# Fourier layer: spectral mixing with four frequencies per matmul, and the diagonal picked by columns of the identity

### What does this kernel compute?

```python
xf = jnp.fft.rfft2(x)
w1c = w1[..., 0] + 1j * w1[..., 1]
w2c = w2[..., 0] + 1j * w2[..., 1]
out_ft = jnp.zeros((B, O, H, W // 2 + 1), jnp.complex64)
out_ft = out_ft.at[:, :, :m1, :m2].set(jnp.einsum('bixy,ioxy->boxy', xf[:, :, :m1, :m2], w1c))
out_ft = out_ft.at[:, :, H - m1:, :m2].set(jnp.einsum('bixy,ioxy->boxy', xf[:, :, H - m1:, :m2], w2c))
x_fno = jnp.fft.irfft2(out_ft, s=(H, W))
cr, ci = _cft2d(x, m1 // 4, m2 // 4, L_SEG, M_CHEB)
flat = jnp.stack([cr, ci], axis=-1).reshape(B, -1)
h = jax.nn.gelu(flat @ lin1_w + lin1_b, approximate=False)
corr = h @ lin2_w + lin2_b
return x_fno + corr[:, :, None, None]
```

### What was edited?

Four column frequencies (`YQ`) go into the stationary operand, which now has 32 columns (8 of each group: real and imaginary part of four frequencies), and the weights of the same four frequencies are moved, 128 columns. One matmul yields all 4 x 4 pairs of them, of which only the four on the diagonal are wanted. The two halves of the row frequencies go to a bank each, without adding. Both banks are copied whole to `mixes`; then 8 matmuls with every fourth column of the identity as stationary operand, and the wanted columns of `mixes` moved, bring the diagonal to 64 partitions of PSUM, and VectorE and ScalarE copy it to `ot`. The transform back contracts over 64 partitions instead of 128. The weights are laid out by the host in the order of use, and the memsets of `zst` and `ot` are gone.

```diff
+YQ = 4
+YG = KY // YQ
 ZM = 2 * NG
+ZQ = ZM * YQ
...
-        self.loads = [(self.wts[C * g:C * g + C, half * h:half * h + half, :, :].rearrange("i o k y -> i o (k y)"),
-                       d[("w1", "w2")[g // 2]][:, half * h:half * h + half, GX * (g % 2):GX * (g % 2) + GX, :, :].rearrange("i o k y r -> i o (k y r)")) for g in range(NG) for h in range(2)]
+        self.loads = [(self.wts[:, k, :, :, :].rearrange("p r g n -> p (r g n)"), d["spectral"][:, k, :]) for k in range(GX)]
...
-            nc.gpsimd.memset(zst[:, :, :, :, :], 0.0).then_inc(zeroed, 1)
-            nc.gpsimd.memset(ot[:, :, :], 0.0).then_inc(zeroed, 1)
...
-            pe.wait_ge(staged, 4)
-            for y in range(KY):
-                for h in range(2):
+            for h in range(2):
+                pe.wait_ge(staged, 2 * h + 2)
+                for y in range(YG):
                     for part in range(2):
                         for c in range(KH):
                             k = KH * h + c
-                            mm = nc.tensor.matmul(mps[c // 2][C * c:C * c + 2 * ZM, C * y:C * y + C], zst[:, part, k, y, :], wts[:, :, k, 2 * y + part],
-                                                  start=(h == 0 and part == 0), stop=(h == 1 and part == 1))
-            mm.then_inc(mixed, 1)
+                            mm = nc.tensor.matmul(mps[h][C * c:C * c + ZQ, YQ * C * y:YQ * C * (y + 1)], zst[:, part, k, y, :], wts[:, k, part, y, :],
+                                                  start=(part == 0), stop=(part == 1))
+                mm.then_inc(mixed, 1)
...
-            pe.wait_ge(ot_ready, KH)
+            pe.wait_ge(mixes_ready, 2)
+            for y in range(YQ):
+                for h in range(2):
+                    mm = nc.tensor.matmul(pps[y // 2][C * h:C * h + C, YG * C * (y % 2):YG * C * (y % 2 + 1)], ident[:, y::YQ], mixes[:, h, :, y, :], start=True, stop=True)
+                if y % 2:
+                    mm.then_inc(picked, 1)
+
+            pe.wait_ge(ot_ready, 2)
             for h in range(2):
                 for y in range(KY // 2):
                     for q in range(Q):
-                        mm = nc.tensor.matmul(gps[h][C * q:C * q + C, 2 * QROWS * y:2 * QROWS * y + 2 * QROWS], ot[:, KY // 2 * h + y, :], ih[:, q, :], start=True, stop=True)
+                        mm = nc.tensor.matmul(gps[h][C * q:C * q + C, 2 * QROWS * y:2 * QROWS * y + 2 * QROWS], ot[:, y % YQ, (KY // 2 * h + y) // YQ, :], ih[0:2 * C, q, :], start=True, stop=True)
...
             dve.wait_ge(mixed, 1)
-            for c in range(2):
-                nc.vector.tensor_copy(ot[C * c:C * c + 2 * ZM, :, :].rearrange("p y c -> p (y c)"), mps[0][C * c:C * c + 2 * ZM, :]).then_inc(ot_ready, 1)
+            nc.vector.tensor_copy(mixes[:, 0, :, :, :].rearrange("p g y c -> p (g y c)"), mps[0][:, :]).then_inc(mixes_ready, 1)
+            dve.wait_ge(picked, 1)
+            nc.vector.tensor_copy(ot[:, 0:2, :, :].rearrange("p y g c -> p (y g c)"), pps[0][0:2 * C, 0:2 * YG * C]).then_inc(ot_ready, 1)
...
-            act.wait_ge(mixed, 1)
-            for c in range(2, KH):
-                nc.scalar.copy(ot[C * c:C * c + 2 * ZM, :, :].rearrange("p y c -> p (y c)"), mps[1][C * c:C * c + 2 * ZM, :]).then_inc(ot_ready, 1)
+            act.wait_ge(mixed, 2)
+            nc.scalar.copy(mixes[:, 1, :, :, :].rearrange("p g y c -> p (g y c)"), mps[1][:, :]).then_inc(mixes_ready, 1)
+            act.wait_ge(picked, 2)
+            nc.scalar.copy(ot[:, 2:4, :, :].rearrange("p y g c -> p (y g c)"), pps[1][0:2 * C, 0:2 * YG * C]).then_inc(ot_ready, 1)
```

More of the change, by code:

```diff
@@ L1460, in __init__ @@
         cut = Cut(ctx.enter_context(nc.sbuf_tensor("fw_memory", [P, C * GX * KY * 2 + JG * HIDN + C + 2], F)))
-        self.wts = cut.take(P, C, GX, KY * 2)
+        self.wts = cut.take(P, GX, 2, YG, YQ * C)
         self.l1w = cut.take(P, JG, HIDN)
         self.l2w, self.b1s, self.b2s = cut.take(HIDN, C), cut.take(HIDN, 1), cut.take(P, 1)
-        half = C // 2
-        self.loads = [(self.wts[C * g:C * g + C, half * h:half * h + half, :, :].rearrange("i o k y -> i o (k y)"),
-                       d[("w1", "w2")[g // 2]][:, half * h:half * h + half, GX * (g % 2):GX * (g % 2) + GX, :, :].rearrange("i o k y r -> i o (k y r)")) for g in range(NG) for h in range(2)]
+        self.loads = [(self.wts[:, k, :, :, :].rearrange("p r g n -> p (r g n)"), d["spectral"][:, k, :]) for k in range(GX)]
         self.loads += [(self.l1w[C * g:C * g + C, :, :], d["lin1"].rearrange("(c j) n -> c j n", c=C)[:, JG * g:JG * g + JG, :]) for g in range(M1)]
@@ L1483, in __init__ @@
         self.fh, self.fw, self.cw = cut.take(H, FH), cut.take(W, 2, 2 * KY), cut.take(W, 2, 2 * M2)
-        self.ih, self.iw = cut.take(P, Q, 2 * QROWS), cut.take(P, HROWS, W)
+        self.ih, self.iw = cut.take(2 * C, Q, 2 * QROWS), cut.take(P, HROWS, W)
         self.group, self.one = cut.take(P, NG), cut.take(P, JG)
@@ L1517, in stage_fourier @@
         ysb = sb("ysb", [W, FH, C])
-        z = sb("z", [P, GX, KY, 2])
-        zr = sb("zr", [P, GX, KY, 2])
-        zst = sb("zst", [P, 2, GX, KY, 2 * ZM])
+        z = sb("z", [P, GX, YG, 2, YQ])
+        zr = sb("zr", [P, GX, YG, 2, YQ])
+        zst = sb("zst", [P, 2, GX, YG, ZQ])
         flat = sb("flat", [P, JG])
@@ L1524, in stage_fourier @@
         corr = sb("corr", [P, 1])
-        ot = sb("ot", [P, KY, C])
+        mixes = sb("mixes", [P, 2, YG, YQ, C])
+        ot = sb("ot", [2 * C, YQ, YG, C])
         g = sb("g", [P, QROWS, KY, 2])
@@ L1531, in stage_fourier @@
         y_done, y_dve, y_act, z_done, z_step = sem("y_done"), sem("y_dve"), sem("y_act"), sem("z_done"), sem("z_step")
-        zeroed, staged, mixed, ot_ready = sem("zeroed"), sem("staged"), sem("mixed"), sem("ot_ready")
+        staged, mixed, mixes_ready, picked, ot_ready = sem("staged"), sem("mixed"), sem("mixes_ready"), sem("picked"), sem("ot_ready")
         flat_ready, h_done, h_ready, c_done, c_ready = sem("flat_ready"), sem("h_done"), sem("h_ready"), sem("c_done"), sem("c_ready")
@@ L1535, in stage_fourier @@
         block = ctx.enter_context(nc.Block())
-        yps, zps, fps, mps, hps, cps = bank[0:NYB], bank[5:7], bank[0], (bank[1], bank[4]), bank[2], bank[3]
+        yps, zps, fps, mps, hps, cps, pps = bank[0:NYB], bank[5:7], bank[0], (bank[1], bank[4]), bank[2], bank[3], bank[5:7]
         gps, tps, rps = bank[0:2], bank[2:4], bank[4:6]
@@ L1645, in _ @@
                 ks = slice(KH * h, KH * h + KH)
-                modes = zps[h][:, 0:2 * KY * KH].rearrange("p (k y r) -> p k y r", k=KH, r=2)
                 dve.wait_ge(z_done, h + 2)
-                nc.vector.tensor_scalar(z[:, ks, :, :], modes, norm.rstd, None, ALU.mult).then_inc(z_step, 1)
+                nc.vector.tensor_scalar(z[:, ks, :, :, :].rearrange("p k g r y -> p (k g r y)"), zps[h][:, 0:2 * KY * KH], norm.rstd, None, ALU.mult).then_inc(z_step, 1)
                 if h == 0:
                     dve.wait_ge(z_step, 4)
-                    nc.vector.tensor_scalar(z[:, 0, 0, 0:1], zps[0][:, 0:1], shift[:, 0:1], norm.rstd, ALU.subtract, ALU.mult).then_inc(z_step, 1)
+                    nc.vector.tensor_scalar(z[:, 0, 0, 0, 0:1], zps[0][:, 0:1], shift[:, 0:1], norm.rstd, ALU.subtract, ALU.mult).then_inc(z_step, 1)
                 dve.wait_ge(z_step, 5 + 3 * h)
[L1653 to L1656, removed]
+                spread = lambda t: t[:, ks, :, :, :].rearrange("p k g r y -> p (k g) (r y)").unsqueeze(2).broadcast_to([P, KH * YG, NG, 2 * YQ])
+                at_group = group[:, :].unsqueeze(1).unsqueeze(3).broadcast_to([P, KH * YG, NG, 2 * YQ])
+                to = lambda part: zst[:, part, ks, :, :].rearrange("p k g (n m) -> p (k g) n m", n=NG)
                 nc.vector.tensor_tensor(to(0), spread(z), at_group, ALU.mult).then_inc(staged, 1)
-                nc.vector.tensor_scalar(zr[:, ks, :, 0], z[:, ks, :, 1], -1.0, None, ALU.mult).then_inc(z_step, 1)
-                nc.vector.tensor_copy(zr[:, ks, :, 1], z[:, ks, :, 0]).then_inc(z_step, 1)
+                nc.vector.tensor_scalar(zr[:, ks, :, 0, :], z[:, ks, :, 1, :], -1.0, None, ALU.mult).then_inc(z_step, 1)
+                nc.vector.tensor_copy(zr[:, ks, :, 1, :], z[:, ks, :, 0, :]).then_inc(z_step, 1)
                 dve.wait_ge(z_step, 7 + 3 * h)
@@ L1689, in _ @@
             nc.scalar.activation(hb[:, :], hps[:, 0:1], ACT.Gelu, bias=b1s).then_inc(h_ready, 1)
-            act.wait_ge(zeroed, 2)
-            act.wait_ge(mixed, 1)
-            for c in range(2, KH):
-                nc.scalar.copy(ot[C * c:C * c + 2 * ZM, :, :].rearrange("p y c -> p (y c)"), mps[1][C * c:C * c + 2 * ZM, :]).then_inc(ot_ready, 1)
+            act.wait_ge(mixed, 2)
+            nc.scalar.copy(mixes[:, 1, :, :, :].rearrange("p g y c -> p (g y c)"), mps[1][:, :]).then_inc(mixes_ready, 1)
+            act.wait_ge(picked, 2)
+            nc.scalar.copy(ot[:, 2:4, :, :].rearrange("p y g c -> p (y g c)"), pps[1][0:2 * C, 0:2 * YG * C]).then_inc(ot_ready, 1)
```

(11 more changed lines are left out.)

### What did one profiled run look like?

One profiled execution on the slowest core, in us unless ns is written; L12 is line 12 of the kernel. 1 busy time (PEld: TensorE's weight loads), 2 busy tenths in 40 slices (PEclk: granted clock), 3 DMA queues, 4 the chain that ended last, 5 costly groups with the idle time before them and its releaser, 6 DMA issues. The chain is left out here.

```text
span 505.2 us, 14969 instructions; the slowest of 8 cores (494.8 to 505.2 us)
## 1 busy us (share of the span) xinstructions
PE 416.5 (82%) x5935; PEld 285.0 (56%) x5935; DVE 351.9 (70%) x766; ACT 286.4 (57%) x894; POOL 211.1 (42%) x177
## 2 busy tenths in 40 slices
PE   0674996999999999985995989978984696788997
PEld 0353775676777766752431444645553695447885
DVE  3634995999999999976233567778994241675875
ACT  1263995998999989962552666867550110242322
POOL 0005985988889889742025334344000300015000
PEclk9995898999999999997997899989998559889999
DMA  4095783032366311005239844685602300050000
GB/s 132 38 186 142 179 220 89 26 80 60 77 136 145 84 45 28 25 1 130 64 111 182 216 115 95 132 183 81 133 21 54 93 3 4 1 152 13 3 16 32
DMA packets 42554, 44.56 MB, mean 88 GB/s; under 512 B 11632, under 2 KB 38329, under 8 KB 42105
## 3 DMA queue, kind: packets, MB, share of 16 engines
q1 hardware_dynamic: 38924, 36.44, 31.5%
q0 software_dynamic: 2304, 6.43, 4.7%
q10 hardware_dynamic: 1248, 0.64, 0.5%
HBM read 28.92 MB, written 12.51 MB: 82 GB/s over the span
## 5 line engine op out<-in xcount | busy, mean ns | idle before, releaser
L444 ACT ACTIVATE at_probs<-at_sc,at_nmx 128x196 f32<-128x196 f32 x288 | 120.8, 432 | 22.8 <-DVE at_nmx L326 22.5
L295 POOL TENSOR_TENSOR at_probs<-at_probs,at_rs 128x784 f32<-128x784 f32 x72 | 113.7, 1579 | 26.9 <-DVE at_rs L331 26.9
L523 PE MATMUL at_pt<-ident,at_probs 128*98 128x128 f32 x576 | 78.7, 280 | 6.6 <-DVE at_pts L336 3.5
L523 PEld LDWEIGHTS at_pt<-ident,at_probs 128*98 128x98 f32 x576 | 61.2, 130 | 28.9 <-issue 25.6
L1020 ACT ACTIVATE dn_mix<-dn_mps 128x432 f32<-128x432 f32 x96 | 46.2, 531 | 46.7 <-PE dn_mps L879 46.2
L326 DVE TENSOR_REDUCE at_nmx<-at_sc 128x4 f32<-128x784 f32 x72 | 69.4, 964 | 3.8 <-PE at_sc L511 3.7
L510 PE MATMUL at_sc<-at_k_pairs,at_qw 128*128 128x196 f16 x288 | 58.5, 260 | 10.1 <-DVE at_qw L224 8.2
L444 ACT ACTIVATION_READ_ACCUMULATOR at_probs<-at_sc,at_nmx 128x1 f32 x288 | 60.7, 211 | 0.0
L224 POOL TENSOR_TENSOR at_qw<-at_q_pairs,at_hm_wide 128x512 f16<-128x512 f16 x36 | 41.7, 1163 | 41.6 <-DMA at_q_pairs<-attention_queries 40.7
L511 PE MATMUL at_sc<-at_rel_pairs,at_qw 128*128 128x196 f16 x288 | 57.9, 255 | 0.0
L1118 DVE TENSOR_SCALAR dn_mix<-dn_mps 128x432 f32<-128x432 f32 x96 | 53.4, 598 | 4.4 <-PE dn_mps L879 4.3
(11 more groups left out here) (208 smaller groups left out, 637.7 us busy)
## 6 DMA issues: line engine op xcount, KB each, us to landing
fw_memory<-in_w SPq DMA_DIRECT2D x8, 512.0 KB, 5.2
at_vs<-attention_values SPq DMA_DIRECT2D x72, 49.0 KB
deform_corners<-dn_split POOLq DMA_DIRECT2D x10, 243.0 KB, 3.4
at_q_pairs<-attention_queries SPq DMA_DIRECT2D x12, 192.0 KB, 7.4
dn_patch<-deform_pixels SPq DMA_DIRECT2D x6, 384.0 KB
dn_offs<-deform_maps POOLq DMA_DIRECT2D x4, 486.0 KB, 6.3
dn_stack<-deform_corners SPq DMA_DIRECT2D x8, 216.0 KB
attention_values<-at_vrow SPq DMA_DIRECT2D x6, 256.0 KB, 8.5
```

Of the source, the lines that this page charges most:

```text
L295: nc.gpsimd.tensor_tensor(probs[s][p][:, :, :, :], probs[s][p][:, :, :, :], rs[s][:, 2 * p:2 * p + 2, :].unsqueeze(3).broadcast_to([P, 2, ...
L444: nc.scalar.activation(probs[s][p][:, b, j, :], sc[p][:, b, NK * j:NK * j + NK], ACT.Exp, bias=nmx[s][:, 2 * p + b, j:j + 1], accum_out=su ...
L523: mm = nc.tensor.transpose(pt[b % 2][0:HK, o:o + P], probs[s][p][:, b % 2, j, HK * c:HK * c + HK], ident)
```

### How long did it take before?

| | |
|---|---|
| median of 3 runs | 506.65 us (503.83 to 514.17) |
| the profiled execution, its own time | 507.13 us |
| its span on the slowest core (core 3) | 505.2 us |
| spans of the 8 cores | 494.8 to 505.2 us |
| TensorE matmuls busy | 416.5 us (82%) |
| VectorE busy | 351.9 us (70%) |
| ScalarE busy | 286.4 us (57%) |
| Fourier layer on TensorE, first matmul to the end of the layer | 396.4 to about 440.4 us |

### What did the forecast say?

The prediction took the mixing to be bound by how fast TensorE gets instructions. With fewer instructions and the added steps, the transform back starts near 423.0, not 428.9: 5.9 us saved, 500.7 us, range 497.0 to 504.5.

### Faster or slower?

The edit saved 1.2% of the run time.

The kernel takes 499.08 us (median of 6 runs, 497.13 to 502.76) against 505.24 us before (6 runs, 502.21 to 514.17): a ratio of 0.988 with a 95% interval of 0.984 to 0.992, 6.2 us less.

The account below looks back on a forecast made before the run.

Parts of the forecast that it names:

- Bound by how fast TensorE gets instructions: In the Fourier layer's mixing: instruction supply to TensorE sets the pace, 512 instructions in 13.7 us, all on the path.
- 128 columns cost 54 ns at a clock of 0.50 and 27 ns at full clock: Mixing: 128 merged instructions, 89 before the clock rises at about 418.5 and 39 after, ending near 419.8.
- The steps added behind it: Between mixing and transform back: second bank's copy, picking matmuls, a last copy, about 0.1 us per handoff; done near 423.0.
- the picking: After the mixing: 16 instructions, two groups side by side, 1.7 us at clock 0.50 or 0.9 at full clock.
- The copy of the second bank: Behind the mixing: ScalarE copies the second bank, 0.65 us.
- the 256 columns: Last copy after the picking, ahead of the transform back: 0.4 us.
- The transform back takes its 2.8 us as before: Stretch after the mixing and copies: starts near 423.0, unchanged at 2.8 us; full clock only at the range's lower end.
- The sum of the layer: Fourier layer: the transform back starts near 423.0 and not 428.9, 5.9 us saved.
- The memsets and weight loads lie off the path: Memsets and weight loads of the Fourier layer: not on the path, so no term in the sum.
- The way to slower: Mixing: changing stationary operands stop columns running side by side; 14 to 27 us, kernel near 515; slower by over 2%: 0.03.

### Why was the prediction right?

The forecast was 500.7 us, 5.9 less than the 506.65 known then, with a range of 497.0 to 504.5 and 87% for a change within 2%. Measured were 499.08 us, 1.2% or 6.2 us less than the kernel before. The direction, the size and what bounds the stretch were right; two terms were sized too long, and how near the total came is in part luck, since effects outside the sum cancelled.

The main cause: the mixing of 512 matmul instructions ran at the pace at which TensorE's instructions are fetched, and with 128 of four times the columns it no longer does. In the kernel before each block of 128 matmuls and their weight loads began 2.3 to 2.5 us after a packet of 16 KB had moved on the instruction queue, and TensorE stood still until then. The mixing fell from 12.5 to 5.8 us (median of eight cores). With the same new operands and layout, but each matmul cut into four, so that 512 instructions are back, the kernel took 510.2 us and the three gaps of 1.15 to 1.80 us returned after the same counts of instructions. Cut into two (256 instructions) it took 499.7 us, without a gap. The new weight layout alone, on the kernel before, took 505.0 us, no gain, though 128 matmuls then took 1.25 us and not 2.54: only the gaps grew.

The gaps alone are not the whole of it. On the slowest cores the mixing fell from 13.7 to 6.5 us; 3.4 of these 7.2 us were gaps, and the rest is that 512 narrow matmuls took 10.3 us of their own and 128 wide ones take 6.5. The new order of the weights probably has a part in that: the matmuls of the kernel before took 19 to 20 ns for 32 columns at either clock, by which 128 columns would be some 80 ns and the mixing some 10 us. That is an estimate; the merged matmuls with the old order were not run.

- "Bound by how fast TensorE gets instructions": right, by the runs just told. The fetched packets of 16 KB went from 50 to 47. The Trainium skill, page "Runtime: NRT & Kernel Launch", section "Instruction fetch mechanics", says that an engine's instructions are refilled in blocks of 16 KiB, 256 instructions. By that, the trace agrees: after the first 207 matmuls the gaps come each 128 matmuls with their 128 weight loads. The same section calls the cost of crossing such a block "mostly hidden". Here it isn't: TensorE stood for 3.4 us in three gaps on the slowest core of the kernel before, 2.1 to 3.4 us on the eight cores, and the measurement decides.
- That 128 columns cost 54 ns at a clock of 0.50 and 27 ns at full clock, four column groups side by side, and the mixing takes 6.1 us: right. The 27 ns came from 32 matmuls of the deformable layer of the kernel before; the row given for them is of their weight loads, and this one has the columns:

```profile
345.51 0.87 PE L894 MATMUL dn_sps<-dn_mix,dn_patch 128*32 128x96 f32 x32
```

The mixing took 6.5 us on the slowest core, where the clock rose 5.8 us after the mixing's start and not 4.8; 106 instructions at 54 ns and 22 at 27 are 6.3. The other cores lie between 4.9 and 6.3 us from first to last start, by where the clock rises.
- The steps added behind it, from the mixing's end at 419.8 to the transform back at 423.0, 3.2 us: 2.3 us were measured. The terms as they are named add up to 3.05 us, and the mixing's to an end at 419.6, so the rounding alone took 0.4 us from the gain. The term that was too long is the picking, 1.7 us, which took 1.10, since the clock was full by then. For each clock by itself it was sized too short: 0.9 forecast and 1.10 measured at 1.00, 1.7 forecast and 1.93 measured at 0.50 (with the mixing matmuls cut into four). The copy of the second bank (0.65 forecast, 0.59 measured) and of the 256 columns (0.4 and 0.37) were right.
- "The transform back takes its 2.8 us as before": this step missed. It took 1.56 us; the prediction had the full clock only as the lower end of its range. The prediction took the clock of 0.50 from the profiled core of the kernel before; the clock had fallen there after the gaps of the mixing and the wait of 1.45 us for the copies. In the profiles of two kernels with gaps in the mixing (cut into four, and the new layout alone on the kernel before) all 16 cores ran it in 2.5 us or more; in the two without gaps (after, and cut into two) none of the 12 cores read did, 1.3 to 1.4 us. In the kernel before, with gaps too, three of eight cores did, so gaps don't always bring the lower clock. Cutting the same matmuls into four and into two differs in the gaps and gave the two clocks on every core read: there, less waiting ahead made the following matmuls faster. The gain of this stretch was 0.5 us in the median and 1.2 us on the slowest core.
- What the prediction left out is that the clock can fall again later. On four of the eight cores of the kernel after, the granted clock went from 1.00 to 0.50 in the last transposes and matmuls of the layer (on core 1 at about 418.1, 3.3 us after the transform back began), and from the transform back's start to the last layer they took 11.9 us, the other four 10.5. The median is 11.2, against 10.9 before: in the median the 0.5 us were lost again.
- The sum of the layer, 5.9 us, with no gain beyond the transform back's start: 5.7 us in the median of the cores, none of it beyond that start, but by two effects that cancel and not because the clock stayed; 7.7 us on the slowest ones, of which 1.3 lie beyond it.
- "The memsets and weight loads lie off the path": right. On the slowest core before, the memsets ended at 396.8 us, and VectorE first wrote into the cleared tile at 410.1. The new weight layout and loads alone left the kernel's time where it was (505.0 us, ratio 1.001).
- The way to slower, that the columns don't run side by side: it didn't happen; 128 instructions of 128 columns at 107 ns or more would be 14 us and were 6.5.
- Not foreseen: 2.5 us (median; 3.6 on the slowest cores) came back in the last layer of the profiled execution, and about as much was won ahead of the layer, where the slowest core's mixing began 3.3 us earlier. Neither is shown to be a doing of the change: the first matmul of the layer comes at 389.3 to 391.3 us in the median of the cores of each of the five kernels read on all eight of them (389.3 is the kernel after, 391.3 the kernel before), while the cores of the kernel before alone lie between 386.6 and 398.0. These two nearly cancel, and so the 6.2 us measured are near the 5.7 of the layer.

### What carries over to other kernels?

Where many small matmuls follow each other, count instructions beside columns: a timeline that is dense for some hundred instructions and then has gaps of an "issue" kind at even distances, 128 matmuls here, shows a fetch limit, and there four times the multiplications in a quarter of the instructions were cheaper (6.5 us against 13.7), even with steps of 2.3 us behind it to throw the unwanted products away, where copies of 1.4 us stood before. Merge only as far as the gaps last: the same matmuls cut into two, 256 instructions of 64 columns, took the same time (a merging of two frequencies instead of four was not run). Under a fetch limit a faster matmul gains nothing: with the weights in the new order but 512 instructions, 128 matmuls took half the time and the mixing 12.2 us in place of 12.5. And when a gap ahead of a stretch is removed, ask what clock the stretches behind it ran at before their times are carried over.

### What did the runs show of the hardware beyond that?

A GpSimd instruction of the last layer takes about 1 us or about 6 us, on nearly identical schedules. Two cores of the same execution of the kernel after: core 7, the slowest, and core 0. First core 7, timeline:

```profile
440.68 8.55 DVE L1954 SCALAR_TENSOR_TENSOR fc_vsb<-fc_hv,fc_tap,fc_vsb 128x384 f32<-128x384 f32 x16
...
443.55 7.31 POOL L1936 TENSOR_SCALAR fc_xs<-fc_xs,fc_inner 96x20 f32<-96x20 f32 x4 [2.11 <-DMA fc_xs<-fc_xn]
...
450.28 5.49 PE L2017 MATMUL fc_qps<-fc_wk,fc_xs 99*128 99x128 f32 x24 [2.09 <-POOL fc_xs L1936]
```

And core 0, timeline:

```profile
436.64 8.58 DVE L1954 SCALAR_TENSOR_TENSOR fc_vsb<-fc_hv,fc_tap,fc_vsb 128x384 f32<-128x384 f32 x16
...
439.50 2.18 POOL L1936 TENSOR_SCALAR fc_xs<-fc_xs,fc_inner 96x20 f32<-96x20 f32 x2 [2.55 <-DMA fc_xs<-fc_xn]
441.85 1.94 POOL L1936 TENSOR_SCALAR fc_xs<-fc_xs,fc_inner 96x16 f32<-96x16 f32 x2 [0.18 <-DMA fc_xs<-fc_xn]
...
443.64 2.94 PE L2017 MATMUL fc_qps<-fc_wk,fc_xs 99*128 99x128 f32 x24
```

On core 7 one of the four instructions took 5.9 us and ended 0.2 us after VectorE's run of 16 did. TensorE waited 2.1 us for GpSimd; its granted clock was 1.00 ahead of the wait and 0.50 from 451 to 456, and its next 24 matmuls took 5.49 us and not 2.94. Of the 44 cores read in the six kernels, 29 had such an instruction, and their last layer took 64.5 us or more; the other 15 had 61.9 to 63.5. It strikes kernels with and without the change (4 of 8 cores before, 6 after, 7 with the mixing cut into four, 5 with the layout alone, 6 with half of the mixing left out, and 1 of the 4 cores read with it cut into two). The Trainium skill, page "SBUF — State Buffer", section "SBUF: two separate sides", says that VectorE and GpSimd share a port pair as an exclusive lock, held for the whole instruction, and that a VectorE instruction with two inputs in SBUF takes it against a GpSimd instruction that reads SBUF. These rows fit that in that both engines work on SBUF, and the VectorE instruction reads `fc_hv` and `fc_vsb`. But a VectorE instruction of that run lasts 0.53 us, so the GpSimd one was held over some ten of them. No run here took one of the two away, so the cause is argued and not shown; why the wait is 1 us on one core and lasts to the end of the run of 16 on another stays open.

The distance of the blocks in the mixing was 3.5 to 4.0 us on the cores of the kernel before, 3.5 to 3.7 us on the slowest core with the matmuls cut into four (128 in 1.93 us) and also with the new weight layout alone (1.25 to 1.91 us), so it doesn't follow the pace of the matmuls between. It has two parts. A block begins 2.3 to 2.8 us after its packet of 16 KB has moved, and that packet moves 1.5 to 1.6 us after the block before has begun on the slowest core of the kernel before, and 1.0 us after on its core 0, whose blocks lie 3.5 us apart, and with the matmuls cut into four. What sets either part stays open.
